# Softmax sums of one half of the heads: late keys' exponentials added on VectorE ahead of TensorE's ones products

**Trace summary.** One profiled execution on the slowest core, in us unless ns is written; L12 is line 12 of the kernel. 1 busy time (PEld: TensorE's weight loads), 2 busy tenths in 40 slices (PEclk: granted clock), 3 DMA queues, 4 the chain that ended last, 5 costly groups with the idle time before them and its releaser, 6 DMA issues.

```text
span 233.5 us, 4533 instructions
## 1 busy us (share of the span) xinstructions
PE 213.4 (91%) x1814; PEld 144.1 (62%) x1814; DVE 139.7 (60%) x306; ACT 118.3 (51%) x169; POOL 73.5 (31%) x137
## 2 busy tenths in 40 slices
PE   7979987979999999999998799978979999999995
PEld 6644354535345348444766567755666898999884
DVE  2889988625383595699471573653834464356424
ACT  2286778983761851465127348438465624224230
POOL 7464147403000591691173164110404040031000
PEclk9999999999999999999999999999999999999999
DMA  6910660000006107000702500000000000000000
GB/s 220 401 83 3 139 231 3 1 0 3 0 5 150 31 6 178 4 0 18 167 0 72 114 4 0 3 0 3 3 1 3 0 0 25 0 0 27 22 0 22
DMA packets 5920, 11.33 MB, mean 49 GB/s; under 512 B 792, under 2 KB 4988, under 8 KB 5132
## 3 DMA queue, kind: packets, MB, share of 16 engines
q1 hardware_dynamic: 5900, 11.06, 16.6%
HBM read 10.42 MB, written 0.63 MB: 47 GB/s over the span
## 4 chain that ended last, share of the span: by engine, by line
PE 66%; DVE 15%; ACT 9%; issue 4%; POOL 2%; DMA 2%; ACTq 0%; DVEq 0%
PE banks L1607 14%; PE banks L1353 10%; PE banks L1321 7%; PE banks L1381 6%; PE banks L1371 5%; PE banks L1466 5%; ACT probs L633 4%; ACT probs L677 3%; PE banks L1645 3%; PE banks L1659 3%; PE banks L1470 2%; DVE qss L791 2%; PE banks L1261 2%; PE banks L1411 2%; DMA x<-in_x 2%
## 5 line engine op out<-in xcount | busy, mean ns | idle before, releaser
L966 DVE TENSOR_TENSOR probs<-probs,eb 128x1024 f32<-128x1024 f32 x24 | 31.6, 1354 | 3.1 <-ACT probs L633 2.8
L677 ACT ACTIVATE probs<-banks,shift 128x1024 f32<-128x1024 f32 x24 | 25.7, 1111 | 13.8 <-PE banks L1470 13.8
L633 ACT ACTIVATE probs<-banks,key_shift,kin 128x1024 f32<-128x1024 f32 x24 | 28.1, 1201 | 6.1 <-PE banks L1374 4.5
L1321 PE MATMUL banks<-qt,kT 64*128 64x512 f32 x96 | 25.9, 632 | 1.9 <-ACT probs L633 1.8
L1353 PE MATMUL banks<-probs,kvt 128*64 128x512 f32 (+1 forms) x128 | 23.3, 496 | 0.0
L463 POOL TENSOR_TENSOR o_raw<-o_raw,spread 128x256 f32<-128x256 f32 x16 | 15.2, 982 | 24.0 <-DMA spread<-softmax_inverse_sums 24.0
L1466 PE MATMUL banks<-qt 32*128 32x256 f32 (+1 forms) x256 | 13.9, 341 | 3.9 <-DVE qt L956 2.0
L1607 PE MATMUL banks<-keys_space,wb 128*128 128x256 f32 x72 | 17.3, 382 | 0.0
L710 ACT ACTIVATE o_raw<-banks 128x512 f32<-128x512 f32 x12 | 7.2, 598 | 19.5 <-PE banks L1607 19.5
L1242 PE MATMUL banks<-wa,on 128*128 128x512 f32 x32 | 15.6, 605 | 1.4 <-DVE probs L799 1.2
L1353 PEld LDWEIGHTS banks<-probs,kvt 128*64 128x64 f32 x128 | 7.8, 137 | 12.9 <-issue 12.2
(11 more groups left out here) (226 smaller groups left out, 409.0 us busy)
## 6 DMA issues: line engine op xcount, KB each, us to landing
spread<-softmax_inverse_sums SPq DMA_DIRECT2D x8, 512.0 KB, 5.8
eb<-bias_table SPq DMA_DIRECT2D x4, 512.0 KB, 6.3
wb<-in_wb SPq DMA_DIRECT2D x1, 1842.0 KB, 9.5
wa<-in_wa SPq DMA_DIRECT2D x1, 1192.0 KB, 6.5
x<-in_x SPq DMA_DIRECT2D x1, 512.0 KB, 3.8
out<-x SPq DMA_DIRECT2D x4, 128.0 KB, 1.8
rows<-in_rows SPq DMA_DIRECT2D x1, 456.0 KB, 4.5
softmax_inverse_sums<-zin SPq DMA_DIRECT2D x16, 4.0 KB
```

The lines of the kernel that those rows point to most:

```text
L633: nc_.activation(pb[c], sc[:, 1024 * (c % 2):1024 * (c % 2 + 1)], ACT.Exp, bias=key_shift[:, b, k:k + 1], scale=kin[:, b, k:k + 1]).then_i ...
L677: nc_.activation(pb[2 * (0, 2, 1)[n] + i], pair_of(("s", b, n, i)), ACT.Exp, bias=shift2[:, 3:4]).then_inc(s["pair_act"], 1)
L966: v.tensor_tensor(p, p, w, ALU.mult).then_inc(s["mult_done"], 1)
L1321: last = mm(out.rearrange("p (m i) -> p m i", m=rhs.shape[1]), lhs, rhs, start=True, stop=True)
```

**Starting point.**

- time, median of 3 runs: 235.27 us (235.21 to 235.56)
- the profiled execution: 235.19 us
- its span in the trace: 233.5 us
- granted TensorE clock: 1.00 of full speed
- TensorE matmul busy: 213.4 us (91%)
- VectorE busy: 139.7 us (60%)
- ScalarE busy: 118.3 us (51%)
- GpSimd busy: 73.5 us (31%)
- chain that ended last: TensorE, VectorE, ScalarE: 66%, 15%, 9%

**Task.**

```python
q = l2norm(q) * q_scale
k = l2norm(k) * k_scale
sim = jnp.einsum('bhid,bjd->bhij', q, k) * SCALE
...
sim = sim + attn_bias
neg = -jnp.finfo(sim.dtype).max
causal = jnp.triu(jnp.ones((n, n + 1), dtype=bool), k=2)
sim = jnp.where(causal, neg, sim)
...
attn = jax.nn.softmax(sim, axis=-1)
out = jnp.einsum('bhij,bjd->bhid', attn, v)
out = out.transpose(0, 2, 1, 3).reshape(b, n, HEADS * DIM_HEAD)
return ln(out @ Wout, g_out)
```

**Change tried.** VectorE adds, for the second half of the heads, the weighted exponentials of the late keys to those of the early keys for the same heads and the last 128 queries (128x1024 elements) into `late_sum`, a part of a space that is idle then. `sums(b, 1)` reads the early keys only for the first 128 queries (128 columns in place of 256) and the added ones for the last 128. The first half of the heads is summed as before.

```diff
+        late_sum = keys_space[:, B * S:B * S + 1024]
...
+            def add_late(b):
+
+                dve.wait_ge(s["mult_done"], 6 * b + 6)
+                if b:
+                    dve.wait_ge(s["z_done"], 2 * b)
+                early = probs[:, 3:5].rearrange("p k (e m i) -> p k e m i", e=2, m=2)[:, :, :, :, P:S]
+                late = pb[5].rearrange("p (e k m i) -> p k e m i", e=2, k=2, m=2)
+                v.tensor_tensor(late_sum.rearrange("p (k e m i) -> p k e m i", k=2, e=2, m=2), early, late, ALU.add).then_inc(s["late_added"], 1)
...
                 weigh(b, 3)
                 weigh(b, 4)
                 weigh(b, 5)
+                add_late(b)
                 weigh_extra(b + 1)
                 weigh(b + 1, 0)
                 weigh(b + 1, 1)
...
             weigh(2, 5)
+            add_late(2)
             stats_y(0)
...
             weigh(3, 4)
             weigh(3, 5)
+            add_late(3)
             stats_y(1)
...
-                late = pb[3 * g + 2].rearrange("p (e m i) -> p e m i", e=2, m=4)
+                if g:
+                    pe.wait_ge(s["late_added"], b + 1)
+                late = pb[2].rearrange("p (e m i) -> p e m i", e=2, m=4)
+                added = late_sum.rearrange("p (k e m i) -> p k e m i", k=2, e=2, m=2)
                 for e in range(2):
                     for part in range(2):
                         for r in range(4):
-                            out = zb[32 * r:32 * (r + 1), 0:S]
+                            rows_ = slice(32 * r, 32 * (r + 1))
+                            first = 512 * e + S * (r % 2)
                             if part == 0:
-                                rhs = pb[3 * g + r // 2][:, 512 * e + S * (r % 2):512 * e + S * (r % 2 + 1)]
+                                width = P if g else S
+                                out, rhs = zb[rows_, 0:width], pb[3 * g + r // 2][:, first:first + width]
                             else:
-                                out, rhs = out[:, P:S], late[:, e, r]
+                                out, rhs = zb[rows_, P:S], added[:, r // 2, e, r % 2] if g else late[:, e, r]
```

More of the change, by code:

```diff
@@ L270, in adaln_ffn @@
             kx_ready root_ln root_exp root_steps q_proj qsq_ready qss_raw qss_ready qinv_ready qn_ready q_turned qt_ready
-            qk_chunk qk_x exp_done px_exp px_ready mult_done pv_done z_done o_evac
+            qk_chunk qk_x exp_done px_exp px_ready mult_done late_added pv_done z_done o_evac
             zmax_done zinv_ready zinv_stored zinv_spread on_ready y_done y_parts y_stat y_var y_rstd y_norm x2_done
```

**After the run.** Faster: a run takes 0.65% less time than it did.

| | before | after |
|---|---|---|
| time, median | 235.24 us (235.21 to 235.56, 4 runs) | 233.69 us (233.47 to 233.93, 4 runs) |
| ratio, 95% interval | | 0.9935 (0.9923 to 0.9947) |
| the profiled execution | 235.19 us | 233.65 us |
| its span in the trace | 233.5 us | 231.9 us |
| granted TensorE clock | 1.00 | 0.999 |

The changed kernel is 1.55 us (0.65%) faster. TensorE is busy 1.8 us less and VectorE 4.4 us more, and the time follows TensorE.

The account below looks back on a forecast made before the run. TensorE was taken to bound the kernel where the change acts. From 235.27 us, 1.92 us came off for four shorter sums and 0.1 us was added for collisions: 233.45 us, range 232.9 to 234.5.

Parts of the forecast that it names:

- The place on the chain: Between softmax passes, second-half sums (1.44 us) and ScalarE's exponential of chunk 3 (1.21 us) are on the chain, fourth sum too.
- The size of the saving: TensorE's second-half sums: time proportional to columns, 0.48 us less per call, four times, 1.92 us in all.
- the fear that narrow products cost more than half of wide ones: Second-half sums on TensorE: a smaller gain, down to perhaps 0.25 us a call; no separate chance given.
- The additions fit into the gaps: VectorE: four additions of about 1.2 us, 4.8 us in all, fit gaps of over 5, 1.97 and 1.79 us.
- The way to the slower side: Third and fourth additions delay the statistics, 1.5 us each beside GpSimd: 3.0 against 1.92 us, 236.35 us; slower 0.04.
- The 0.1 us for collisions: VectorE ahead of the third and fourth batches' output statistics: 0.1 us of the gain lost to small collisions.

**Why the prediction was right.**

**The main cause.** The kernel became 1.55 us faster because four calls of the sums on TensorE, each on the chain of waits, took 1.01 in place of 1.44 us. They have 2,048 columns to stream in place of 3,072. In the traces the stretch from the first sums of batch 0 to the output statistics of batch 2 shrank from 75.21 to 73.49 us, by exactly 4 x 0.43 us. With the narrower products alone, which leaves the early keys of the last 128 queries out of these sums, and no addition on VectorE, the kernel took 233.85 us; with the additions made but the sums as wide as before it took 235.28 us, against 235.22 us of the kernel before beside both. So the gain is TensorE's, and the added work neither helped nor cost as far as runs that spread over 0.5 to 0.7 us can tell.

**The place on the chain: right.** The forecast said that ScalarE's exponential of chunk 3, the first chunk of the second half of the heads, waits until the previous batch's second-half sums are done and that the scores of chunk 5 wait for that exponential, so that a shorter sum moves all of it forward; and that the fourth batch's sum is on the chain as well. In the trace after, all four sums are on the chain at 1.01 us, and nothing new came between them.

**The size of the saving: a little too large.** The forecast took a call's whole time as proportional to its columns: 0.48 us less each, 1.92 us in all. Measured were 0.43 us and 1.72 us. About 0.15 us of a call does not shrink with the columns: with eight products of 256 columns in place of sixteen of 128 (the late keys left out) a call took 1.00 against 1.01 us. So the fixed part belongs to the call, not to the product, and the fear that narrow products cost more than half of wide ones was without ground here. The columns taken away, at one for each cycle of the granted 2.4 GHz, give the right term: 1024/2400 = 0.43 us. What the fixed part is stays open.

**The additions fit into the gaps: right, and closely.** Each took 1.22 us against the 1.2 us forecast. They were taken to meet gaps of over 5 us for two batches, and of 1.97 and 1.79 us ahead of the output statistics for the others. The forecast worried that TensorE would arrive there earlier while VectorE would not. With the shorter sums and no additions the two statistics came 0.75 and 1.19 us earlier, counted from the first sums, but the gaps were still 1.77 and 1.35 us: VectorE's work before them moved forward with TensorE's for the most part. With the additions 0.70 us of the third gap was left, and the timeline marks none before the fourth, where 0.07 us lie between the addition's end and the end of the output product. With every addition made twice the kernel took 234.31 us, 0.62 us more than the changed one: there the statistics were pushed back by 0.44 and 0.81 us and the chain ran through VectorE. The way to the slower side, additions that cost their whole length of 3.0 us, did not come about: VectorE would have waited for the output product for that time, and the additions lie where GpSimd has no multiplications and took 1.22 us each, not 1.5.

**The 0.1 us for collisions: not seen in the changed kernel's trace, though there is one close by.** The forecast put 0.1 us on collisions between the additions and the statistics, and the stretch shows none. It did not name another: GpSimd's scaling of the first outputs must end before the output product that TensorE now reaches earlier. In the profiled execution of the changed kernel it did (77.55 + 8.47 = 86.02 us, needed at 87.53 us). In the three other runs with shorter sums the scaling took 9.45 to 9.47 us. With the additions made twice it still ended in time, at 87.11 us. With the narrower products alone it ended at 87.41 us and TensorE began the product 0.07 us late, though the profile names no wait there; with eight wide products it ended at 87.67 us, and TensorE began 0.19 us late.

The forecast of 233.45 us was 0.24 us low. The sums' fixed part made it 0.20 us too low, and the 0.1 us put in for collisions took half of that back. What is left, 0.14 us, is not resolved by runs that lie between 233.47 and 233.93 us: first loads that land later, by 0.18 us in the profiled execution, would account for it, and a wait for GpSimd in some executions for a part.

**What to carry to other kernels.**

Work moved from the engine on the chain to another pays in full when each piece lands in a gap of the other engine, so look at every place where it lands, not at the busy share: here two gaps of 1.97 and 1.79 us, 1.77 and 1.35 us once TensorE came earlier, had to hold 1.22 us each, and making every addition twice cost 0.62 us. For a shorter call of products like these, subtract the columns taken away at the granted clock and leave the call's fixed part alone. Look also at what a third engine must have done by the time that TensorE now arrives: here it was GpSimd, with 0.19 us of waiting in one run and probably 0.07 us in another. Measure the gain between two rows that stand in both chains of waits: differences of a few tenths at the first loads are then out of the number.

**What the hardware showed that was not expected.**

Sixteen products of 128 columns cost what eight of 256 cost (1.01 and 1.00 us), in a call whose products go round four groups of 32 output rows.

GpSimd's eight multiplications of 128x256 elements took very different times beside different work of VectorE. In the timeline of the changed kernel (start, us, work, idle before):

```profile
77.55 8.47 POOL L464 TENSOR_TENSOR o_raw<-o_raw,spread 128x256 f32<-128x256 f32 x8 [22.96 <-DMA spread<-softmax_inverse_sums]
...
117.72 5.71 POOL L464 TENSOR_TENSOR o_raw<-o_raw,spread 128x256 f32<-128x256 f32 x8
```

In the first stretch VectorE works mostly on the 128x1024 multiplications of two tensors in SBUF, and the eight take 8.47 us; in the second it has none of that kind and is idle for a third of the time, and they take 5.71 us. With the narrower products alone the first eight began at 77.96 us and took 9.45 us:

```profile
77.96 9.45 POOL L464 TENSOR_TENSOR o_raw<-o_raw,spread 128x256 f32<-128x256 f32 x8 [23.41 <-DMA spread<-softmax_inverse_sums]
```

One by one, each of the eight took either 0.72 to 0.74 us or 1.70 to 1.71 us in these two traces: five short and three long in the changed kernel, four and four with the narrower products alone. The long ones are those that begin while VectorE is at its 128x1024 multiplications. In the changed kernel the second of the eight began at 78.23 us, 0.11 us before VectorE's first multiplication, and the last at 85.28 us, 0.13 us before VectorE took them up again, and both were short. With the additions made twice the second began 0.14 us after VectorE's first and took 1.71 us, and those eight took 9.45 us. So the whole difference of 1 us is one multiplication that began just before VectorE's or just after. "GPSIMD Engine Reference" of the Trainium skill, section "Specifications", says that GpSimd shares its memory interface with VectorE and contends with instructions that have two inputs in SBUF. These rows fit that; no run isolated it.
